# Moving memory-to-memory weight copies from the attention stage to the first pass of a transformer block on 8 cores

**Profile.** The page is one execution under the profiler, slowest core; times in us unless marked ns, Lnnn a source line. Parts: engine busy times, 40 slices in busy tenths (PEclk is TensorE's granted clock), DMA queues, the critical chain, the costliest instruction groups (busy, mean ns, idle before and its releaser), DMA issues.

```text
span 2757.1 us, 58617 instructions; the slowest of 8 cores (2745.6 to 2757.1 us)
## 1 busy us (share of the span) xinstructions
PE 2688.2 (98%) x20008; PEld 1609.6 (58%) x20148; DVE 1705.1 (62%) x3040; ACT 1148.8 (42%) x1769; POOL 689.8 (25%) x792
## 2 busy tenths in 40 slices
PE   5999999999999999999999999999999999999998
PEld 3544444444444456666666666666666666666665
DVE  5636666666665456666666666665666766665664
ACT  3426777777778523223332133332332223332331
POOL 2314455655554321111110011111110011111101
PEclk9999999999999999999999999999999999999999
DMA  8492354544454999999999977777778877777766
GB/s 192 109 174 45 66 74 67 71 71 68 69 65 70 199 162 143 143 144 146 146 145 203 191 132 131 130 123 128 132 130 225 152 130 133 133 127 128 133 137 104
DMA packets 153983, 349.44 MB, mean 127 GB/s; under 512 B 48992, under 2 KB 71648, under 8 KB 153568
## 3 DMA queue, kind: packets, MB, share of 16 engines
q0 software_dynamic: 80080, 245.40, 58.3%
q1 hardware_dynamic: 71312, 89.11, 13.2%
q10 hardware_dynamic: 2304, 11.17, 1.3%
HBM read 530.68 MB, written 56.62 MB: 213 GB/s over the span
## 4 chain that ended last, share of the span: by engine, by line
PE 94%; DMA 2%; issue 1%; DVE 1%; ACT 1%; POOL 0%; DVEq 0%; POOLq 0%; another core or an unknown queue 0%; ACTq 0%; SPq 0%
PE PS L585 63%; PE PS L448 14%; PE PS L500 5%; PE PS L519 4%; PE PS L426 2%; PE PS L471 2%; PE PS L407 2%; PE PS L397 1%; DMA xin<-xk 1%; DMA Wk<-Wk 1%; DMA W<-h_d 1%; ACT eT L647 0%; PE PS L385 0%; DVE st L710 0%; DVE st L711 0%
## 5 line engine op out<-in xcount | busy, mean ns | idle before, releaser
L661 ACT ACTIVATE ROW<-ROW,cv 128x342 f32<-128x342 f32 (+1 forms) x384 | 222.8, 580 | 954.7 <-DVE ROW L920 954.7
L647 ACT ACTIVATE eT<-PS 128x1024 bf16<-128x1024 f32 (+1 forms) x496 | 472.1, 1005 | 167.2 <-PE PS L500 166.1
L585 PE MATMUL PS<-Ah,W 128*128 128x342 bf16 (+1 forms) x2688 | 402.9, 308 | 0.1
L585 PE MATMUL PS<-Bh,W 128*128 128x342 bf16 (+1 forms) x2496 | 374.2, 308 | 0.0
L585 PEld LDWEIGHTS PS<-Ah,W 128*128 128x128 bf16 x2688 | 261.3, 97 | 131.9
L585 PEld LDWEIGHTS PS<-Bh,W 128*128 128x128 bf16 x2496 | 242.6, 97 | 122.6
L585 PE MATMUL PS<-At,X 128*128 128x342 bf16 (+1 forms) x1792 | 281.0, 308 | 2.7 <-DVE X L906 2.7
L585 PE MATMUL PS<-At,W 128*128 128x342 bf16 (+1 forms) x1792 | 280.8, 308 | 0.6 <-DMA W<-h_d 0.6
L1140 POOL DMA_DIRECT2D W<-h2sl x192 | 101.8, 531 | 675.9 <-PE PS L585 586.5
L585 PE MATMUL PS<-Bt,X 128*128 128x342 bf16 (+1 forms) x1664 | 260.3, 308 | 0.0
L585 PE MATMUL PS<-Bt,W 128*128 128x342 bf16 (+1 forms) x1664 | 260.2, 308 | 0.0
(11 more groups left out here) (124 smaller groups left out, 3539.9 us busy)
## 6 DMA issues: line engine op xcount, KB each, us to landing
W<-h2sl POOLq DMA_DIRECT2D x192, 512.0 KB, 7.3
W<-h1sl POOLq DMA_DIRECT2D x156, 512.0 KB, 7.4
W<-w_d SPq DMA_DIRECT2D x48, 512.0 KB, 7.4
xin<-xk SPq DMA_DIRECT2D x32, 512.0 KB, 7.7
WG<-w POOLq DMA_DIRECT2D x32, 512.0 KB, 7.9
W<-h_d SPq DMA_DIRECT2D x24, 512.0 KB, 9.0
out<-AC POOLq DMA_DIRECT2D x32, 256.0 KB, 17.4
w_d<-w3sl POOLq DMA_DIRECT2D x32, 256.0 KB, 8.9
```

Of the source, the lines that this page charges most:

```text
L585: m = e.matmul(bank[:, 0:n], W[r][:, c, :], ops[PRODUCTS[r]][:, c, 0:n], start=(c == 0), stop=(c == 15))
L647: e.activation(eT[u % 4][:, 0:w], PS2[M_OF[u] % 2][:, 0:w], AF.Exp, scale=0.125).then_inc(s_exp, 1)
L661: e.activation(R_[:, 0:n], R_[:, 0:n], AF.Gelu, bias=0.0, scale=cv[:, c0:c0 + 1]).then_inc(s_ac, 1)
```

**Starting point.**

| | before |
|---|---|
| time, median of 3 runs | 2758.57 us (2757.11 to 2762.72) |
| profiled execution | 2758.69 us, span 2757.1 us |
| spans of the cores | 2745.6 to 2757.1 us, granted clock 0.995 to 0.997 |
| TensorE (PE) busy | 2688.2 us, 98% |
| VectorE (DVE) busy | 1705.1 us, 62% |
| ScalarE (ACT) busy | 1148.8 us, 42% |
| GpSimd (POOL) busy | 689.8 us, 25% |
| queue q0 (GpSimd's), time of its packets | 58.3% of 16 engines' span |
| HBM read, written | 530.68 MB, 56.62 MB |

**Reference program.**

```python
xn = layernorm(x)                                   # x: 4 x 4096 x 1024
# attention: 16 heads of 64, linear position bias
q, k, v = xn @ Wq + bq, xn @ Wk + bk, xn @ Wv + bv
ctx = softmax(q @ k.T / 8 + slope[h] * (pos_k - pos_q)) @ v
# feed-forward: weights in {-1, 0, 1} with a scale per output feature
h = silu((xn @ w1.T) * s1) * ((xn @ w2.T) * s2)     # 4096 hidden
h = gelu((h @ h1.T) * sh1)                          # 4096 x 4096
h = gelu((h @ h2.T) * sh2)                          # 4096 x 4096
return x + ctx @ Wo + bo + (h @ w3.T) * s3
```

**Change tried.** The 24 copies of h1 quarters leave the loop of the attention stage. In the first pass two quarters are copied behind each step instead of one: w3 in steps 0 to 15, h1 in steps 16 to 27. In the first pass the first three steps' weights are now loaded from the float32 slabs with a cast; the second and third pass still take them from `h1_d`.

```diff
@@ gpsimd_program, attention stage @@
-            if f % 9 == 5 and f // 9 < 8 * NCAST:
-                e.wait_ge(s_f[1], f)
-                narrow_copy(f // 36, f // 9 % 4)
@@ load_quarter @@
-            if y == 0 and j < NCAST:
-                e.wait_ge(l_h1, 64 * 2 * NCAST)
-                slab = h1_d[j + half * NCAST]
-            else:
-                slab = (h1sl, h2sl)[y][j + half * 16]
+            slab = (h1sl, h2sl)[y][j + half * 16]
@@ loop over the steps J @@
             store_result(J, 3)
-            if J < 32:
-                narrow_copy(2 * NCAST + J // 8 + 4 * (J // 4 % 2), J % 4)
+            if J < 16:
+                for q in (2 * J % 4, 2 * J % 4 + 1):
+                    narrow_copy(2 * NCAST + J // 4 + 4 * (J // 2 % 2), q)
+            elif J < 28:
+                for q in (2 * J % 4, 2 * J % 4 + 1):
+                    narrow_copy(J // 2 - 8, q)
```

**After the run.** The kernel now needs 1.3% more time.

The changed kernel takes 2796.47 us (median), the kernel before 2757.84 us in the same comparison: ratio 1.0133, 95% interval 1.0115 to 1.0151. It is slower, by 38.6 us, and the time lies inside the range of the prediction, 32 us under its point.

The account below looks back on a forecast made before the run. The prediction took DMA as the limit just behind TensorE, overloaded by two copies a step: 2758.6 + 71 (steps) + 3 (hand-over) = 2833 us, lowered to 2828 for better packet overlap; range 2775 to 2862, slower by over 0.2% at 0.83.

Parts of the forecast that it names:

- DMA is the limit just behind TensorE in the first pass: First pass over the hidden layers: TensorE busy for all of 300 us, DMA engines for 0.97 of that time.
- Nothing is gained by taking the copies out of attention: Attention stage: 24 copies leave, DMA is at 0.46 and TensorE waits for none of it; gain about 0.
- A step's DMA work of 19.3 us: First pass, steps 0 to 27: 12.5 + 2 x 3.4 = 19.3 us of DMA work against 16.4 of matmuls.
- 12.5 us for the four loads of a step: First pass: DMA time of a step without its copies, from the second pass's busy share of 0.76 of 16.4 us.
- 3.4 us for each copy: First pass: DMA time one copy adds, (0.97 - 0.76) x 16.4, more than the 3.1 us of one load.
- 2.9 us over a step's matmuls: First pass: DMA work beyond the 16.4 us of matmuls in each step; times 28 steps it is 81 us.
- Ten us of backlog hidden by the lead of the loads: First pass: loads issued some 18 us ahead hide about 10 us of the 81 us first, leaving +71 us.
- 3 us at the hand-over: Hand-over: loads of steps 0 and 1 read twice the bytes while the queue is full; 3 us added.
- The way to the other side, a copy that costs by bytes as half a load (1.6 us): First pass: a step needs 15.6 us, copies fit, time not slower, about 2757 us; within 0.2% got 0.11, faster 0.06.
- packets that overlap better in a full queue: Full DMA queue: better overlap may take a part back, so the forecast was 2828 us instead of 2833.

**Why the prediction was right in direction and range, and too high by 32 us.**

**The cause.** Two copies a step make the first pass wait for DMA. The full queue needs 17.7 us for the loads and copies of a step, where the matmuls need 16.4: 30.0 us of the 38.6 lost, in 29 steps. Another 8.4 are lost at the hand-over from attention, where the first steps' weights are read as float32, and the rest of the kernel is unchanged. With two copies a step as the only change the kernel lost 1.43% [1.09, 1.77]; with the cast loads of the first steps alone it lost 0.50% [0.33, 0.67]; and with all of the change but copies that read half the bytes without a cast, the 29 steps took 474.7 us (475.4 before the change), and only 0.51% remained.

**DMA is the limit just behind TensorE in the first pass: right.** One copy a step left TensorE busy for 360 of 360 us; the second brought the landing time of a weight load from about 8 to 20.5 us, and from step 5 to 7 on stopped TensorE in most steps, at the load with the shortest lead, 18.8 us from issue to use. The overload was small, 1.3 us in 17.7, so the direction hung on a few per cent of DMA work.

**Nothing is gained by taking the copies out of attention: right in the main.** The DMA share there fell from 0.46 to 0.34, and the step 0 loads were issued 1.8 us earlier by the median of the cores, less than their spread of 10 us.

**A step's DMA work of 19.3 us: too high, and this is the term that missed.** The prediction took the busy share of a queue that was not full as time used up: 12.5 us for the four loads of a step, and 3.4 us for each copy, from the difference of 0.97 with copies and 0.76 without. A full queue did the four loads and two copies in 17.7 us. With a third copy a step took 20.5, so one more copy is 2.8 us, and the loads are (17.7 - 2 x 2.8) / 4 = 3.0 us each. So 12.5 was 12.1, and 6.8 was 5.6: the copy was mis-sized most, and it costs about as much as a load, not more. A difference of two shares is a weak source: for the same work at the same pace of TensorE the cores of the kernel before show 0.97 to 1.00 in the first pass (1100 to 1400 us) and 0.74 to 0.79 in the second (1600 to 1900 us), which allows 3.0 to 4.3 us. Nor does a share near 1 say that TensorE will stop: with one copy a step and the cast loads it was 0.95 to 1.02 by core without a stop in the steps after the hand-over, and with two full copies it was 1.03. The predicted 2.9 us over a step's matmuls was in fact 1.3.

**Ten us of backlog hidden by the lead of the loads: right in kind.** With the change, steps 2 to 4 took 16.4 us on every core and the first slow one was step 5, 6 or 7: some four steps at 1.3 us, about 5 us hidden by my estimate. With two copies a step and the hand-over left as it was, the first slow step was 7 to 10 and the later ones took 18.1 us: some six steps at 1.7 us, about 10 us. After that the loss is steady, and 24 steps at 1.3 us are 31 us, against 30.0 measured. Why the full queue was slower in the second case (35.4 us lost in the 29 steps), so that the two parts lose 1.43% and 0.50% alone and only 1.33% together, was not isolated.

**3 us at the hand-over: too low.** It took 8.4 us more, and 10.2 with that part alone; on the slowest core that was one stop of 9.8 us. The queue was full already, with additions to the output, activations and weights, and twelve loads that each read twice as much went into it, those of step 2 too, which the prediction left out. The last load of step 1 landed after 25.2 us by the median of the cores, where it took 17.0. The granted clock was 0.54 over 10 us in TensorE's wait, against 0.83 before the change: nearly all of it at 1.2 GHz in place of 2.4.

**The way to the other side, a copy that costs by bytes as half a load (1.6 us): it did not happen.** A price by all bytes that cross to or from memory, 0.79 MB read and written for a copy and 1.05 MB read for a load, puts 5.77 MB into 17.7 us, 326 GB/s, and makes a copy three quarters of a load, 2.4 us. Copies that read half as much without a cast did fit under the matmuls, as this price says, but a third copy cost 2.8 us, more than it says. The Trainium skill, page "HBM Reference", section "Specifications (TRN2)", states about 358 GB/s of memory bandwidth per core when both cores of a pair stream; the 326 GB/s here lies 9% below it. No run here tells the memory's limit from that of the core's own DMA engines. The length of the rows is not it: half as many rows of twice the length left the ratio at 1.0147 against 1.0133.

Two errors had opposite signs: 41 us too much for the steps, 5 us too little for the hand-over. Another 5 us had been taken off for packets that overlap better in a full queue, which no run shows as such. So the forecast time was 32 us too high.

**What to carry to other kernels.**

Work that TensorE doesn't wait for is free only until the DMA queue is full: here one copy a step cost nothing, and the second cost its overload in each step once the lead of the loads was used up. Don't price a transfer by a difference of busy shares in a queue with room; put one more into a full queue and measure. Here a copy between DRAM tensors cost about as much as a load of twice its bytes. When a queue is shared, find the load with the shortest lead from issue to use, and try what stands ahead of it: a copy put there made this kernel slower.

**What the runs showed of the hardware that was not expected.**

- A copy from DRAM to DRAM of 512 KB read and 256 KB written cost 2.8 us of a full queue, about as much as a load of 1 MB read and 512 KB written into SBUF (3.0 us). Halving what it reads, with the cast gone, let two copies a step fit in 16.4 us; doubling the length of its rows changed nothing.
- The same DMA work in another order took 10.4 us more over 29 steps, at the same busy share of 1.03.
- A busy share of 1.02 (core 0, 1040 to 1400 us) went with no stop of TensorE, both with the cast loads alone and with the half-read copies; 1.03 went with stops in most steps.
- Short stops cost TensorE more than their length: with a third copy a step the granted clock was 0.92 over 360 us, and 96 matmuls that take 14.27 us took 17.02 in one such cycle, at a granted clock of 0.83, right behind a wait for a load:

```profile
1113.64 17.02 PE PS L586 x96
```
